# A second of sixteen scan states with its input product on GpSimd and its decay in PSUM

## The edit

State 12 goes the way of state 8 as well. The constants that counted one such state count two (`OWNS`, `PLAIN`, `plain_upto`); the row of B for state 12 is loaded in slot 8 and its input product made by GpSimd after the product of state 8; ScalarE writes its decay to PSUM, in slot 10, once the scan of state 10 has ended (in m1 the decay of state 12 stood in the same slot and went to one of four SBUF buffers). TensorE no longer spreads the row of state 12 and VectorE no longer multiplies it. GpSimd's `block_in` moves from slot 7 to slot 6. Both states share one buffer for the row (`b_row`) and one for the product (`own_in`). The softplus is unchanged.

```diff
--- before.py
+++ after.py
@@ -79,7 +79,7 @@
 
 def decays(m):
 
-    return (NS - 1) * m.n + -(NS - 2) * FIRST1 if m.m1 else m.n
+    return PLAIN * m.n + -(PLAIN - 1) * FIRST1 if m.m1 else m.n
 
 
 def over_scans(eng, body):
@@ -124,12 +124,18 @@
 
 N_CONSTS = 6
 POOL_LINKS = 2
-OWN = 8
+OWNS = (8, 12)
+PLAIN = NS - len(OWNS)
+
+
+def plain_upto(s):
+
+    return s + 1 - sum(o <= s for o in OWNS)
 
 
 def fed(q, s):
 
-    return (NS - 1) * q.n + s + 1 - (1 if s > OWN else 0)
+    return PLAIN * q.n + plain_upto(s)
 
 
 
@@ -336,6 +342,8 @@
         ph = Scans()
         U = 8
 
+        OWN_LOADS, OWN_INPUTS = ((2, 8), (4, 8))
+
         def g_par(s):
 
             return s % 2
@@ -436,7 +444,7 @@
 
                 sp.wait_ge(ph.parts_out, 16 * (m.n + 1))
                 carry_wait(sp, passed)
-                wait(sp, ph.bbc, (NS - 1) * (m.n - 1))
+                wait(sp, ph.bbc, PLAIN * (m.n - 1))
                 sp.dma_start(bcp[m.par][0:3 * NS, :], parts_dram[m.par]).then_inc(ph.bcp, 16)
 
             def load_c(q, s):
@@ -448,12 +456,13 @@
                 wait(sp, ph.prod, g - 3)
                 sp.dma_start(c_sb[s % 4][:], bc_dram[q.par][NS + s:NS + s + 1, :].broadcast_to([P, L])).then_inc(ph.c_in[s % 4], 16)
 
-            def load_own(q):
-
+            def load_own(q, i):
+
+                s = OWNS[i]
                 sp.wait_ge(ph.bc_rows, 16 * (q.n + 1))
                 carry_wait(sp, passed)
-                wait(sp, ph.own_b, q.n)
-                sp.dma_start(b_row[:], bc_dram[q.par][OWN:OWN + 1, :].broadcast_to([P, L])).then_inc(ph.b_row, 16)
+                wait(sp, ph.own_b, len(OWNS) * q.n + i)
+                sp.dma_start(b_row[:], bc_dram[q.par][s:s + 1, :].broadcast_to([P, L])).then_inc(ph.b_row, 16)
 
             def load_x(b):
 
@@ -498,8 +507,8 @@
                     if s == 8 and q.image_in(MID_MEAN) is not None:
                         store_x1(q.image_in(MID_MEAN))
                     load_c(q, s)
-                    if s == 2:
-                        load_own(q)
+                    if s in OWN_LOADS:
+                        load_own(q, OWN_LOADS.index(s))
 
             over_scans(sp, body)
             for p in range(2):
@@ -627,9 +636,9 @@
                     wait(pool, (ph.shift0, ph.shift1)[1 - m.par], 64 * (before.half + 1))
                     nc.gpsimd.tensor_tensor(stage[:], image_of(R, m), rstd[:], ALU.mult).then_inc(ph.xp, 1)
 
-                def own_input(q):
-
-                    pool.wait_ge(ph.b_row, 16 * (q.n + 1))
+                def own_input(q, i):
+
+                    pool.wait_ge(ph.b_row, 16 * (len(OWNS) * q.n + i + 1))
                     nc.gpsimd.tensor_tensor(own_in[:], dtu[q.par][:], b_row[:], ALU.mult).then_inc(ph.own_b, 1)
 
                 def split(m):
@@ -649,7 +658,7 @@
                     pool.wait_ge(ph.poly, 4 * m.n + 2 * h + 2)
                     if h == 0:
                         wait(pool, ph.da, decays(m + -1))
-                        wait(pool, ph.own_a, m.n - 1)
+                        wait(pool, ph.own_a, len(OWNS) * (m.n - 1))
                         wait(pool, ph.dtu, 2 * (m.n - 1))
                     nc.gpsimd.tensor_tensor(dt[m.par][:, cols], relu[:, cols], logs[:, cols], ALU.add).then_inc(ph.dt, 1)
 
@@ -659,7 +668,7 @@
                     pool.wait_ge(ph.dt, 2 * m.n + h + 1)
                     if h == 0:
                         pool.wait_ge(ph.us, 2 * m.n + 1)
-                        wait(pool, ph.dbu, (NS - 1) * (m.n - 1))
+                        wait(pool, ph.dbu, PLAIN * (m.n - 1))
                     nc.gpsimd.tensor_tensor(dtu[m.par][:, cols], dt[m.par][:, cols], us[m.par][:, 0, cols], ALU.mult).then_inc(ph.dtu, 1)
 
                 def gated(m):
@@ -689,7 +698,7 @@
                     nc.gpsimd.tensor_tensor(R[:, b * HL:(b + 1) * HL], xc[b % 2][:], mrs[:], ALU.mult).then_inc(mid_out, 1)
 
                 pool.sem_inc(ph.res, B)
-                in_slot = 7
+                in_slot = 6
                 split_slot = 9
                 dt_slots = (10, 11)
                 step_slots = (11, 12)
@@ -704,8 +713,8 @@
                         product(q, s)
                         if not first and s == 2:
                             gated(q + -1)
-                        if s == 4:
-                            own_input(q)
+                        if s in OWN_INPUTS:
+                            own_input(q, OWN_INPUTS.index(s))
                         if left > 0 and s == split_slot:
                             split(q + 1)
                         if left > 0 and s in dt_slots:
@@ -759,12 +768,12 @@
 
             def scan_part():
 
-                def own_decay(q):
-
-                    o = V_A + (OWN if q.m1 else 0)
+                def own_decay(q, s):
+
+                    o = V_A + (s if q.m1 else 0)
                     a = wpost[q.par][:, o:o + 1]
-                    act.wait_ge(ph.scan, NS * q.n + OWN - 1)
-                    nc.scalar.activation(bbc_flat[g_par(OWN)], dt[q.par][:], ACT.Exp, scale=a).then_inc(ph.own_a, 1)
+                    act.wait_ge(ph.scan, NS * q.n + s - 1)
+                    nc.scalar.activation(bbc_flat[g_par(s)], dt[q.par][:], ACT.Exp, scale=a).then_inc(ph.own_a, 1)
 
                 def decay(q, s):
 
@@ -772,8 +781,8 @@
                     if s == 0:
                         act.wait_ge(ph.dt, 2 * q.n + 2)
                         act.wait_ge((ph.wpost0, ph.wpost1)[q.par], 16 * (q.half + 1))
-                    if s == OWN:
-                        own_decay(q)
+                    if s in OWNS:
+                        own_decay(q, s)
                         return
                     if q.k is None and q.n == FIRST1 and s < 4:
                         act.wait_ge(ph.scan, NS * FIRST1 - (NS if s == 0 else 0))
@@ -966,8 +975,8 @@
                                 decay(q + 1, 0)
                             else:
                                 decay_all(q + 1)
-                        if not q.m1 and s == OWN - 2:
-                            own_decay(q)
+                        if not q.m1 and s + 2 in OWNS:
+                            own_decay(q, s + 2)
                         if left > 0 and s == 3:
                             tables(q + 1, s)
                         if left > 0:
@@ -1080,7 +1089,7 @@
                                                 start=True, stop=True)
                     last.then_inc(ph.bbc, 1)
 
-                assert 0 < OWN < NS - 1
+                assert 0 not in OWNS and NS - 1 not in OWNS
 
                 def sum_states(q, s, h):
                     g = NS * q.n + s
@@ -1206,7 +1215,7 @@
                     for s in range(NS):
                         lag = (q, s - 2) if s >= 2 else None if first else (q + -1, NS - 2 + s)
                         for h in range(2):
-                            if h == 0 and s + 1 < NS and s + 1 != OWN:
+                            if h == 0 and s + 1 < NS and s + 1 not in OWNS:
                                 spread_b(q, s + 1)
                             elif h == 0 and s + 1 == NS and left > 0:
                                 spread_b(q + 1, 0)
@@ -1369,7 +1378,7 @@
                     if s == 0:
                         dve.wait_ge(ph.dtu, 2 * q.n + 2)
                     if q.m1:
-                        dve.wait_ge(ph.da, decays(q) + (s + 1 - (1 if s > OWN else 0)))
+                        dve.wait_ge(ph.da, decays(q) + plain_upto(s))
                     elif s == 0:
                         dve.wait_ge(ph.da, q.n + 1)
                     wait(dve, ph.prod, g - 3)
@@ -1379,9 +1388,10 @@
                 def states(q, s):
 
                     g = NS * q.n + s
-                    if s == OWN:
-                        dve.wait_ge(ph.own_a, q.n + 1)
-                        dve.wait_ge(ph.own_b, q.n + 1)
+                    if s in OWNS:
+                        own = len(OWNS) * q.n + OWNS.index(s) + 1
+                        dve.wait_ge(ph.own_a, own)
+                        dve.wait_ge(ph.own_b, own)
                         wait(dve, ph.prod, g - 3)
                         nc.vector.tensor_tensor_scan(hst[s % 4][:], bbc_flat[g_par(s)], own_in[:], 0.0, ALU.mult, ALU.add).then_inc(ph.scan, 1)
                         return
@@ -1417,7 +1427,7 @@
                         for j in range(4):
                             step_size(q, j)
                     for s in range(NS):
-                        if s != OWN:
+                        if s not in OWNS:
                             input_term(q, s)
                         if left > 0 and s in mid_steps:
                             step_size(q + 1, mid_steps[s])
```

## The program it belongs to

```python
def step(h, inp):                      # Mamba-1; in Mamba-2 the decay is the same for all states
    u_t, dt_t, B_t, C_t = inp
    h = jnp.exp(dt_t[..., None] * A) * h + (dt_t * u_t)[..., None] * B_t[:, None, :]
    y_t = jnp.einsum('bds,bs->bd', h, C_t)
    return (h, y_t)
...
dt = jax.nn.softplus(dt_r @ dt_w + dt_b)
y = selective_scan(uc, dt, A, Bm, Cm, Dp)
y = y * jax.nn.silu(z)
```

## Where the time went without the edit

| | |
|---|---|
| median of 3 runs | 4058.25 us (4055.66 to 4058.26) |
| profiled execution: time, span | 4055.74 us, 4053.8 us |
| busy over the span | DVE 93%, PE 85%, POOL 81%, ACT 57% |
| busy in the 1,000 us from 1500 to 2500 (m1) | DVE 992.0, POOL 909.0, PE 868.7, ACT 626.5 us |
| granted TensorE clock, mean | 0.971 |

### One profiled run, no edit

The page is one execution under the profiler, slowest core; times in us unless marked ns, Lnnn a source line. Parts: engine busy times, 40 slices in busy tenths (PEclk is TensorE's granted clock), DMA queues, the critical chain, the costliest instruction groups (busy, mean ns, idle before and its releaser), DMA issues.

```text
span 4053.8 us, 39869 instructions
## 1 busy us (share of the span) xinstructions
PE 3457.0 (85%) x9296; PEld 1346.8 (33%) x9296; DVE 3789.8 (93%) x2774; ACT 2304.9 (57%) x2738; POOL 3278.0 (81%) x1850
## 2 busy tenths in 40 slices
PE   3889888899888888889888888888888888877888
PEld 1333333333333333333333333333333333332222
DVE  3999999999999999999999999999999999995556
ACT  2444344454666656666566666666666666644665
POOL 3888888999999998998899989999899899982000
PEclk8999999999999999999999999999999999998999
DMA  5555555655655555555555555555555555552322
GB/s 158 179 190 181 184 188 186 196 184 189 200 178 190 179 183 188 182 183 184 180 187 184 182 186 180 185 185 181 186 180 185 187 178 188 179 170 88 135 100 92
DMA packets 259275, 711.52 MB, mean 176 GB/s; under 512 B 56865, under 2 KB 75041, under 8 KB 259073
## 3 DMA queue, kind: packets, MB, share of 16 engines
q1 hardware_dynamic: 259200, 710.66, 53.0%
HBM read 654.24 MB, written 22.74 MB: 167 GB/s over the span
## 4 chain that ended last, share of the span: by engine, by line
issue 32%; DVE 26%; POOL 16%; PE 13%; ACT 9%; DMA 1%; DVEq 1%; SPq 1%; POOLq 0%; ACTq 0%
POOL prod L621 14%; DVE psum L1377 13%; DVE hst L1389 9%; PE psum L1091 4%; PE psum L1288 2%; DVE psum L1400 2%; ACT raw L849 2%; PE psum L1111 2%; ACT raw L850 2%; PE psum L1277 2%; ACT raw L879 2%; DVE hid L1501 1%; ACT logs L889 1%; PE psum L1244 1%; PE psum L1079 1%
## 5 line engine op out<-in xcount | busy, mean ns | idle before, releaser
L621 POOL TENSOR_TENSOR prod<-hst,c_sb 128x1024 f32<-128x1024 f32 x1024 | 2408.9, 2358 | 333.9 <-DVE hst L1389 304.4
L1389 DVE TENSOR_TENSOR_SCAN hst<-dA,psum 128x1024 f32<-128x1024 f32 x960 | 2194.2, 2286 | 28.9
L1091 PE MATMUL psum<-prod,ident 128*128 128x512 f32 x4096 | 1998.3, 611 | 41.4 <-POOL prod L621 40.8
L1377 DVE TENSOR_TENSOR psum<-dtu,psum 128x1024 f32<-128x1024 f32 x960 | 1160.5, 1209 | 3.1 <-POOL dtu L663 3.0
L781 ACT ACTIVATE dA<-dt,wpost 128x1024 f32<-128x1024 f32 x720 | 817.8, 1144 | 401.0 <-DVE hst L1389 376.3
L1091 PEld LDWEIGHTS psum<-prod,ident 128*128 128x128 f32 x4096 | 791.7, 195 | 751.2 <-issue 520.2
L1079 PE MATMUL psum<-bcp,select 128*128 128x512 bf16 x1920 | 588.7, 389 | 422.7 <-DVE hst L1389 406.8
L1079 PEld LDWEIGHTS psum<-bcp,select 128*128 128x128 bf16 x1920 | 139.7, 98 | 1142.5 <-DVE hst L1389 950.4
L1111 PE MATMUL psum<-xin,wpre 128*128 128x512 f32 (+1 forms) x960 | 395.1, 615 | 25.4 <-DMA xin<-R 23.2
L825 ACT ACTIVATE raw<-psum 128x512 f32<-128x512 f32 x128 | 75.9, 595 | 453.1 <-PE psum L1111 453.1
L1501 DVE TENSOR_TENSOR hid<-hid,gbc 128x1024 f32<-128x1024 f32 x128 | 152.7, 1222 | 116.8 <-ACT hid L1030 116.6
(11 more groups left out here) (159 smaller groups left out, 2463.7 us busy)
## 6 DMA issues: line engine op xcount, KB each, us to landing
c_sb<-bc_rows SPq DMA_DIRECT2D x1024, 512.0 KB, 3.8
b_row<-bc_rows SPq DMA_DIRECT2D x64, 512.0 KB, 4.8
gbc<-gate_rows SPq DMA_DIRECT2D x64, 512.0 KB, 7.1
xin<-stage SPq DMA_DIRECT2D x192, 128.0 KB, 3.7
wpre<-wall_dram_m SPq DMA_DIRECT2D x48, 322.0 KB, 4.1
xin<-R SPq DMA_DIRECT2D x64, 128.0 KB, 3.6
bc_rows<-rows SPq DMA_DIRECT2D x64, 128.0 KB, 4.3
wpre<-wall_dram_m SPq DMA_DIRECT2D x16, 386.0 KB, 4.3
```

The costliest lines, as they stand in the source:

```text
L621: nc.gpsimd.tensor_tensor(prod[g_par(s)][:], hst[s % 4][:], c_sb[s % 4][:], ALU.mult).then_inc(ph.prod, 1)
L1091: i = nc.tensor.matmul(ypsum[:, h, :], ident[:], prod[g_par(s)][:, h * HL:(h + 1) * HL], start=(s == 0), stop=(s == NS - 1))
L1377: nc.vector.tensor_tensor(bbc_flat[g_par(s)], dtu[q.par][:], bbc_flat[g_par(s)], ALU.mult).then_inc(ph.dbu, 1)
L1389: nc.vector.tensor_tensor_scan(hst[s % 4][:], dA[s % 4 if q.m1 else q.par][:], bbc_flat[g_par(s)], 0.0, ALU.mult, ALU.add).then_inc(ph.sca ...
```

## Expected

VectorE was taken to set the time in the scans: 64 products off its path save 77 us, 34 us come back through ScalarE, 43 us stay. Forecast 4,015 us, between 3,988 and 4,045.

## Measured

The kernel needs nearly the same time, 0.21% less.

| | before | after |
|---|---|---|
| median | 4056.99 us (4054.18 to 4061.63, 20 runs) | 4048.28 us (4046.06 to 4053.41, 20 runs) |
| ratio | | 0.9979, interval 0.9972 to 0.9986 |
| span of the profiled execution | 4053.8 us | 4049.3 us |
| busy in 1500 to 2500 us: DVE, POOL, PE | 992.0, 909.0, 868.7 us | 980.3, 949.1, 861.1 us |
| granted TensorE clock, mean | 0.971 | 0.981 |

What follows compares the result with a forecast made beforehand.

Steps and rivals of the forecast that it cites:

- VectorE bounds, and the product lies on its path: In the scans: VectorE sets the time; one input product less in each of 64 blocks takes off 77 us.
- What ScalarE gives back: ScalarE's moved decay of state 12 delays the next block's softplus steps, so 34 of the 77 us come back.
- The first part: Decay of state 12 waits for state 10's scan; the next block's softplus logarithm behind it costs VectorE some 0.3 us.
- The second wait: In 48 blocks of the second kind, VectorE's next polynomial step waits some 0.3 us more, behind the second logarithm and square.
- So it should fit, with GpSimd about as full as VectorE, catching up only early in the next block: GpSimd's added product of 2.363 us per block fits in the 4.9 us a block it waits for scans.
- The way named for the other side: Between states 8 and 13 VectorE waits for a free state buffer, 1.5 us a block: 4,077 us; chance of slower 0.09.

## Looking back

### Why the prediction was wrong

**The cause of the small gain.** Moving the input product of a second state from VectorE to GpSimd made the kernel 8.7 us faster (ratio 0.9979) where 43 us were forecast. The saving on VectorE was there, about 42 us between the first and the last block; some 32 us of it went into waits of VectorE for TensorE, nearly all at the seam between two blocks, that the kernel before did not have. The new 2.36 us product puts GpSimd behind: at one seam it took up state 12 some 3.4 us after its scan, and 0.3 us before the change. TensorE adds up GpSimd's products and spreads VectorE's rows of B in one queue, so a late product holds up the next row. With GpSimd's product cut to 64 of its 1,024 columns and all else kept, the kernel took 4024.1 us, 24 us less, and VectorE's waits for these rows fell from 31.0 to 9.7 us: the 18.9 us of them after 1300 us went, and 8.8 us stayed where Mamba-2 layers give way to Mamba-1. With the product whole and TensorE's skip product (four matmuls, 1.88 us, between the sum of state 12 and the next block's first row) moved four states earlier in the queue, it took 4034.9 us, 13 us less; the same move on the kernel before changed nothing (4057.0). The extra product alone, with nothing taken off VectorE, made the kernel before 17 us slower (4074.9).

**VectorE bounds, and the product lies on its path.** Right. The forecast took 64 products off VectorE's path, 77 us at 1.209 us each; in place, between two short softplus steps, it took 1.13 us from start to start (2040.72 to 2041.85), so 72 us.

**What ScalarE gives back.** The forecast had the first logarithm of the next block's softplus, behind the moved decay, some 0.3 us late, and 0.3 us more in the Mamba-1 blocks for a second step: 34 us. The timeline of the changed kernel, ScalarE and VectorE around states 10 to 12 of a Mamba-1 block:

```profile
2033.98 1.12 ACT L776 ACTIVATE psum<-dt,wpost 128x1024 f32<-128x1024 f32 x1 [1.70 <-DVE hst L1399]
...
2034.45 1.22 DVE L1386 TENSOR_TENSOR psum<-dtu,psum 128x1024 f32<-128x1024 f32 x1
...
2035.04 0.70 ACT L898 ACTIVATE logs<-raw,cst 128x512 f32<-128x512 f32 x1
...
2035.85 0.69 DVE L1414 SCALAR_TENSOR_TENSOR logs<-psum,logs 128x512 f32<-128x512 f32 x1 [0.18 <-ACT logs L898]
...
2038.65 0.67 DVE L1410 SCALAR_TENSOR_TENSOR psum<-psum,raw 128x512 f32<-128x512 f32 x1
...
2039.36 0.69 DVE L1414 SCALAR_TENSOR_TENSOR logs<-psum,logs 128x512 f32<-128x512 f32 x1
```

The first part is right: the decay waits 1.70 us for the scan, and from the product to the step behind it went 1.40 us (2034.45 to 2035.85) and not 1.13, 0.27 us. The second wait did not come: the step at 2038.65 starts at once. In its place the two steps of the softplus now stand back to back, the second reading the first's result, 0.71 us from start to start where step and product had taken 0.58 (2040.14 to 2040.72): 0.13 us. Together 0.40 us in 64 blocks, 26 us for 34. So a block without other waits became 56.0 - 55.3 = 0.7 us shorter, and 64 of them would give 45 us, near the 43 forecast.

**"So it should fit, with GpSimd about as full as VectorE, catching up only early in the next block".** This is the step that failed. The forecast set the new product's 2.36 us against the 4.9 us that GpSimd waited in each block, and put the cost of its lateness at nothing. The description held: GpSimd was busy 949 of 1,000 us, and VectorE 980. What was left out is who waits for GpSimd before it has caught up. The forecast asked only whether VectorE would run out of state buffers. It did not ask what stands behind GpSimd's products in TensorE's queue: the next rows of B. In the later Mamba-1 blocks of the kernel before, the next block's first row was ready 2.3 us before VectorE wanted it, at full clock. GpSimd's lateness left mostly 0.6 to 0.9 us of that, and any further delay of TensorE at the seam then reached VectorE. That term, some 32 us of waits, was missing from the sum; 24 us of it came back with the product cut short.

**The way named for the other side.** The forecast's way to a slower kernel was that GpSimd falls so far behind that VectorE waits for a free state buffer. GpSimd falling behind was the right suspect; by a free buffer was the wrong route. No wait of VectorE for a state buffer that GpSimd's products free shows in the changed kernel's waits; what shows of GpSimd's lateness reaches VectorE through TensorE.

**TensorE's clock.** Among the later Mamba-1 blocks it decides which ones lose. The 15 waits after 1300 us, 18.9 us in all and mostly 1.3 to 1.4 us each, all come just behind a stretch at the lower level (1.2 GHz of 2.4); the later seams at full clock kept mostly 0.6 to 0.9 us and show no wait. At one of the 15 the sum and the skip product took 3.00 and 2.60 us, where at the full clock they take about 1.98 and 1.88 us; TensorE had just waited 1.75 us for GpSimd. The nine waits of the blocks where the layers change kind (869 to 1272 us), 10.7 us in all, have no such stretch near them. There TensorE's queue holds another pair of matmuls ahead of the row (1.02 us), and the room in the kernel before was already only 0.4 to 2.0 us. The lower level is no cause by itself: the kernel before had more of it (mean granted clock 0.971, and 0.981 after) and VectorE was busy 6.76 us of a stretch of 6.80 us at 0.50; with only the skip product moved in the kernel before, the mean was 0.980 to 0.983 and the time the same; and with GpSimd's product cut short the mean was 0.970 and nearly all the later Mamba-1 blocks took 55.3 us. No run held the clock at full in the changed kernel, so the clock's share of the 18.9 us is read from the trace. The Trainium skill (TensorE: Matmul & The Clock Gate, "What's actually happening") says that the clock is half or full by how busy the array has lately been; the two levels in the traces, 0.50 and 1.00, agree; no run here tests what sets them.

**TensorE's order.** A sum that waits holds up the row behind it, which needs nothing of it. The Trainium skill (TensorE: Matmul & The Clock Gate, "Step-by-step: what each phase is for") says that matmuls stay in program order and only weight loads are pulled ahead. The trace agrees: after a wait of 1.75 us for a product, the sum, the skip product and the row ran in that order, and the row came 1.39 us late.

**What stays open.** Where Mamba-2 layers give way to Mamba-1, six blocks still took 57.4 to 58.2 us with GpSimd's product cut short, and 8.8 us of waits for the row stayed, where the changed kernel has 10.7. The trace of that run shows GpSimd waiting there for the transfer of the columns of B (1.59 us in one block); no run took that wait away, so the cause of these is not shown.

### What to carry to other kernels

Before work is moved to an engine with idle time, follow its results through every in-order queue that uses them, and see what stands behind: the room is the shortest time in hand along that way (2.3 us here, and 0.4 us where the queue was longer), not the engine's idle share. What the new work leaves of it (0.6 to 0.9 us here) must also hold TensorE's slow stretches. Watch an engine whose wait for the bottleneck shrinks (TensorE's, 241 to 103 us in 2,000): here it became what VectorE waited for. Take a wait away at one place in such a queue and look for it at the next: moving the skip product gave 13 of some 32 us, and smaller waits came up at the row of state 5.

### What the runs showed of the hardware

A stretch of low TensorE clock cost VectorE nothing while TensorE had time in hand (6.80 us at a granted 0.50, VectorE busy for 6.76 of them) and mostly 1.3 to 1.4 us at a seam where only 0.6 to 0.9 us were left at full clock; of the two kernels compared, the one with the higher mean clock (0.981 for 0.971) was the one that paid. Two dependent short steps of VectorE, 674 and 691 ns long, started 0.71 us apart, while a step and a product that does not need it started 0.58 us apart: here the instruction that waited for the one ahead lost the overlap of about 0.1 us that the other had.
